# Cross-attention and mixture of experts: query stack used in place, SyncE's queue and the shared units reordered

### Which function is being tuned?

```python
# x: 8 x 100 x 256, ctx: 8 x 361 x 256, 16 heads of 16, 8 experts, top 2
x = x + xattn(layernorm(x), ctx, Wq, bq, Wk, bk, Wv, bv, Wo, bo)   # softmax(QK^T/4) V, output projection
h = layernorm(x)
scores = softmax(h @ router_w)
sel = top_k(scores + expert_bias, 2)
out_experts = sum over sel of score * swiglu(h, w1[e], w3[e], w2[e])
x = x + swiglu(h, sw1, sw3, sw2) + out_experts
```

### What was edited?

`qst_all` and the copies into `qst` go. The query stack is loaded for one half of the batches into `qst[half]`, with room for the shift rows, and matmuls read it there; `xT_part`, the scratch tiles and `yb` are laid out anew. SyncE, not ScalarE, issues the weight loads; in an iteration it stores both halves of the keys and loads weights before it loads the stacks. The layer norm after attention comes in five groups instead of four, the first routing round starts in the last but one iteration. GpSimd splits the weights of experts 0 to 5 and the shared ones; for experts 6 and 7 VectorE makes the low part. Two shared units run ahead of the routed blocks and six behind. The maxima are written with a stride of two.

```diff
-        qst_all = place(middle, "qst_all", [STACK, H, NT], BF16)
+        qst = [place(middle, "qst0", [ROWS, H, HALF], BF16)]
...
+        qst_at = take(2 * H * HALF)
+        qst.append(place(qst_at, "qst1", [ROWS, H, HALF], BF16))
...
-        LN2 = [range(HB), range(HB, B - 2), range(B - 2, B - 1), range(B - 1, B)]
+        LN2 = [range(0, 2), range(2, HB), range(HB, B - 2), range(B - 2, B - 1), range(B - 1, B)]
+        X2 = [range(HB), range(HB, B - 2), range(B - 2, B - 1), range(B - 1, B)]
-        FRONT = 5
+        FRONT = 2
...
+        def queries(b, first, last, heads):
+            cols = slice(b.n % HB * SQ, (b.n % HB + 1) * SQ)
+            return qst[b.n // HB][first:last, heads, cols]
...
             def load_shift(b, m):
                 sp.wait_ge(s_mt_ev, KC * b.n + m + 1)
-                sp.dma_start(qst[b.odd][STACK:ROWS, m * HM:(m + 1) * HM, :], mts[m][:, :]).then_inc(d_shift[b.odd][m], 16)
+                sp.dma_start(queries(b, STACK, ROWS, slice(m * HM, (m + 1) * HM)), mts[m][:, :]
+                             ).then_inc(d_shift[b.odd][m], 16)
...
+            def load_weights(e):
+                if e < 3:
+                    sp.wait_ge(s_wkv_lo, 2)
+                    sp.wait_ge(s_bias, 1)
+                    sp.wait_ge(d_q[1], 16 * KC)
+                elif e < 5:
+                    sp.wait_ge(s_s_mm, TC * G * HB)
+                elif e == 5:
+                    sp.wait_ge(s_ct_mm, KC * B)
+                    sp.wait_ge(s_kp, KC * B)
+                elif e < E:
+                    sp.wait_ge(s_s_mm, TC * G * (B - E + e + 1))
...
-            def iteration(i, load=True, first=False):
+            def iteration(i, weights):
                 load_shift(i, 1)
-                if first:
+                if i.n == 0:
                     stack_q_parts(1)
-                if load:
+                store_k(i.plus(2), 0)
+                if i.n + 3 < B:
                     load_ctx(i.plus(3))
-                store_k(i.plus(2), 0)
+                store_k(i.plus(2), 1)
+                load_weights(weights)
                 stack_k(i.plus(2), 0)
                 load_shift(i.plus(1), 0)
-                store_k(i.plus(2), 1)
                 stack_k(i.plus(2), 1)
 
             load_shift(at(0), 0)
-            iteration(at(0), first=True)
-            for n in range(1, B - 3):
-                iteration(at(n))
-            iteration(at(B - 3), load=False)
+            for n, e in enumerate((E, 0, 1, 2, 3, 4)):
+                iteration(at(n), e)
             load_shift(at(B - 2), 1)
+            load_weights(5)
+            store_rows(LN2[0])
+            store_rows(LN2[1])
             load_shift(at(B - 1), 0)
             load_shift(at(B - 1), 1)
+            load_weights(6)
...
-            def stack_q(b, m):
-
-                if not (isinstance(b.pair, int) and b.n < 2):
-                    act.wait_ge(s_s_mm, TC * (G * (b.n - 2) + G // KC * (m + 1)))
-                heads = slice(m * HM, (m + 1) * HM)
-                act.activation(qst[b.odd][0:STACK, heads, :],
-                               qst_all[:, heads, bass.ds(b.n * SQ, SQ)], ACT.Copy).then_inc(s_qst, 1)
...
             query(1)
-            load_weights(E)
-            act.wait_ge(d_qst[0], 16 * STACK // HD)
-            stack_q(at(0), 0)
-            stack_q(at(0), 1)
-            stack_q(at(1), 0)
...
             xn2_transposes(2)
             transpose_sums(at(B - 1))
+            transpose_heads(at(B - 1), (s_o_ev, B - 1 + O0))
+            ranks(0)
+            attn_out(at(B - 1))
             pe.wait_ge(s_w, 1)
-            pe.wait_ge(s_exp, TC * G * B + EXP0)
             up(0)
-            transpose_heads(at(B - 1), (s_o_ev, B - 1 + O0))
-            attn_out(at(B - 1))
             up(1)
-            ranks(0)
             xn2_transposes(3)
             hidden_transposes(0)
-            up(2)
             logits_of(2)
             hidden_transposes(1)
-            down(0)
+            ids(0)
             logits_transposes(1)
-            up(3)
-            ids(0)
-            ranks(1)
-            hidden_transposes(2)
+            down(0)
             down(1)
+            ranks(1)
             ids(1)
-            up(4)
             block_rows()
-            hidden_transposes(3)
-            down(2)
...
-                ve.tensor_reduce(negm[:, h:h + 1], bank[banks[h]][0:SQ, 0:SK], AX_X, ALU.max,
+                ve.tensor_reduce(negm[:, h:h + 1, 0], bank[banks[h]][0:SQ, 0:SK], AX_X, ALU.max,
...
+            def weights_lo_of(e):
+                ve.wait_ge(s_w_hi_act, e - 5)
+                for upper, lower, raw in weight_parts(e):
+                    ins = ve.tensor_tensor(lower, raw, upper.bitcast(F32), ALU.subtract)
+                ins.then_inc(s_w, 1)
```

More of the change, by code:

```diff
@@ L142, in xattn_ffn @@
         middle = wb_at + 3 * ONE
-        qst_all = place(middle, "qst_all", [STACK, H, NT], BF16)
-        cx = [place(middle + 2 * H * NT + i * 4 * TC * D, f"cx{i}", [P, TC, D]) for i in range(2)]
-        kf = place(middle + 2 * H * NT + 8 * TC * D, "kf", [P, KC, SK])
+        qst = [place(middle, "qst0", [ROWS, H, HALF], BF16)]
+        cx = [place(middle + 2 * ONE + i * 4 * TC * D, f"cx{i}", [P, TC, D]) for i in range(2)]
+        kf = place(middle + 2 * ONE + 8 * TC * D, "kf", [P, KC, SK])
         kst = [place(wb_at + (6 + i) * ONE, f"kst{i}", [ROWS, H, SKP], BF16) for i in range(2)]
@@ L152, in xattn_ffn @@
                    for i in range(2)]
-        work = part_at
+        xT_part = [[sb(f"xT_part0_{i}", [P, KC, HALF], F32R) for i in range(2)],
+                   [place(part_at + i * 4 * KC * HALF, f"xT_part1_{i}", [P, KC, HALF], F32R) for i in range(2)]]
+        work = part_at + 8 * KC * HALF
+        sil = [place(work + i * 4 * F, f"sil{i}", [P, F]) for i in range(2)]
+        yr = [place(work + 8 * F + i * 4 * D, f"yr{i}", [P, D]) for i in range(YB)]
+        yc = [place(work + 8 * F + (YB + i) * 4 * D, f"yc{i}", [P, D]) for i in range(2)]
+        qst_at = take(2 * H * HALF)
+        qst.append(place(qst_at, "qst1", [ROWS, H, HALF], BF16))
+        work = qst_at
         xTb = [[place(work + (2 * i + j) * 4 * KC * P, f"xTb{i}_{j}", [P, KC, P], F32R) for j in range(2)] for i in range(XB)]
@@ L158, in xattn_ffn @@
         hid = [place(work + i * 4 * F, f"hid{i}", [P, F]) for i in range(2)]
[L159 to L164, removed]
+        kr_at = take(2912 + 4384 + 2 * 4 * TC * H * 2 * HD)
         kr = place(kr_at, "kr", [P, KC, SK])
@@ L167, in xattn_ffn @@
         place_onehot = place(kr_at, "place_onehot", [SQ, B * TOPK, P], BF16)
-        qst_at = take(2 * 2 * H * SQ + 2 * 4 * TC * H * 2 * HD)
-        qst = [place(qst_at + i * 2 * H * SQ, f"qst{i}", [ROWS, H, SQ], BF16) for i in range(2)]
-        vaug_at = qst_at + 4 * H * SQ
+        logitsT = place(kr_at + 4096, "logitsT", [E, NT])
+        vaug_at = kr_at + 2912 + 4384
         vaug = [place(vaug_at + i * 4 * TC * H * 2 * HD, f"vaug{i}", [P, TC, H, 2 * HD]) for i in range(2)]
-        logitsT = place(qst_at, "logitsT", [E, NT])
         block_onehot = place(vaug_at, "block_onehot", [SQ, B * TOPK, 2, VB], BF16)
         block_hit = place(vaug_at + 4 * B * TOPK * VB, "block_hit", [SQ, 12, VB], BF16)
-        yb = place(qst_at, "yb", [SQ, B, TOPK, D])
+        yb = place(kr_at, "yb", [SQ, B, TOPK, D])
         probs_at = take(2 * 4 * TC * GQ)
@@ L424, in half_batches, with tokens, weight_parts @@
             return range(half * HB, half * HB + HB)
+        def tokens(part, c, first, last):
+            half = first // HALF
+            return xT_part[half][part][:, c, first - half * HALF:last - half * HALF]
+        def queries(b, first, last, heads):
+            cols = slice(b.n % HB * SQ, (b.n % HB + 1) * SQ)
+            return qst[b.n // HB][first:last, heads, cols]
+        def weight_parts(e):
+            w, raw = (ws, ws_raw) if e == E else (wb, wb_raw)
+            i = 0 if e == E else e
+            down = [t[:, i, 2 * UP:EW].rearrange("p (c k n) -> p c k n", c=FC, k=2) for t in (w, raw)]
+            return ((w[:, i, 0:UP], w[:, i, UP:2 * UP], raw[:, i, UP:2 * UP]),
+                    (down[0][:, :, 0, :], down[0][:, :, 1, :], down[1][:, :, 1, :]))
         @block.sync
@@ L466, in stack_q_parts, with store_rows @@
                     for k in range(copies):
-                        sp.dma_start(qst_all[first + k:first + copies * HD:copies, :, cols],
+                        sp.dma_start(qst[half][first + k:first + copies * HD:copies, :, :],
                                      q_dram[part, :, cols].rearrange("(h d) t -> d h t", d=HD)).then_inc(d_qst[half], 16)
                     first += copies * HD
-            def load_shift(b, m):
-                sp.wait_ge(s_mt_ev, KC * b.n + m + 1)
-                sp.dma_start(qst[b.odd][STACK:ROWS, m * HM:(m + 1) * HM, :], mts[m][:, :]).then_inc(d_shift[b.odd][m], 16)
+            def load_weights(e):
[10 more added lines that the diff above has]
```

(183 more changed lines are left out.)

84 lines of the change are left out of this document (35 added, 49 removed).

### What does the profiler show before the change?

How to read it: one execution, slowest core, us unless ns; L and a number is a source line. 1 busy time by engine, 2 the same in 40 slices (tenths; PEclk the granted TensorE clock), 3 DMA queues, 4 the chain that set the end, 5 groups by cost and what they waited for, 6 DMA issues and landing times.

```text
span 324.5 us, 6255 instructions
## 1 busy us (share of the span) xinstructions
PE 234.6 (72%) x2150; PEld 184.1 (57%) x2150; DVE 203.6 (63%) x543; ACT 142.7 (44%) x342; POOL 133.8 (41%) x148
## 2 busy tenths in 40 slices
PE   0397337197597869978896698768184999999930
PEld 0286215176566658766874476545153888888720
DVE  4856346156277676848579588486964566556575
ACT  1265221176284738557386237445211355455410
POOL 8563200040083642909251055922407357775410
PEclk9999956789799989979798779987755799999995
DMA  6609998896776967687626944410002213232035
GB/s 151 185 34 200 165 203 182 147 169 127 139 201 118 238 127 138 170 143 140 119 66 118 229 144 122 129 37 13 0 0 68 65 56 104 66 101 75 5 110 193
DMA packets 41484, 38.93 MB, mean 120 GB/s; under 512 B 4785, under 2 KB 37565, under 8 KB 41454
## 3 DMA queue, kind: packets, MB, share of 16 engines
q1 hardware_dynamic: 32190, 27.19, 41.6%
q10 hardware_dynamic: 7344, 7.08, 8.0%
q0 software_dynamic: 1920, 4.27, 4.6%
HBM read 29.50 MB, written 9.92 MB: 121 GB/s over the span
## 4 chain that ended last, share of the span: by engine, by line
PE 41%; DMA 26%; DVE 17%; SPq 6%; issue 3%; ACT 3%; POOL 2%; ACTq 1%; POOLq 0%; DVEq 0%
PE bank L1236 12%; DMA k_parts<-kp 10%; DMA qst<-mts 9%; PE bank L923 4%; PE bank L1259 3%; PE bank L968 3%; SPq L450 3%; PE bank L941 3%; DMA x_all<-in_x_dram 2%; PE bank L952 2%; DVE negm L1371 2%; PE bank L976 2%; PE bank L1263 2%; PE bank L1246 2%; DVE xn L1351 2%
## 5 line engine op out<-in xcount | busy, mean ns | idle before, releaser
L1371 DVE TENSOR_REDUCE negm<-bank 100x1 f32<-100x361 f32 x128 | 63.3, 527 | 55.4 <-PE bank L952 54.7
L726 ACT ACTIVATE probs<-bank 128x400 f32<-128x400 f32 x96 | 44.2, 506 | 37.1 <-PE bank L968 37.1
L590 POOL TENSOR_TENSOR kr<-kf,kp 128x361 f32<-128x361 f32 x16 | 13.6, 853 | 93.1 <-ACT kp L691 93.1
L952 PE MATMUL bank<-kst,qst 112*100 112x361 bf16 x128 | 40.6, 370 | 12.9 <-issue 8.6
L968 PE MATMUL bank<-qst,kst 115*128 115x100 bf16 x384 | 32.9, 219 | 21.3 <-DMA qst<-mts 19.7
L968 PEld LDWEIGHTS bank<-qst,kst 115*128 115x128 bf16 x384 | 24.2, 104 | 31.5 <-DMA qst<-mts 21.3
L1236 PE MATMUL bank<-w_experts,xTb 128*128 x120 | 32.6, 409 | 0.4 <-issue 0.4
L619 POOL TENSOR_TENSOR w_experts<-w_experts_raw,w_experts 128x1024 fp32r<-128x1024 f32 (+1 forms) x16 | 29.2, 1846 | 9.0 <-ACT w_experts L761 8.5
L646 POOL DMA_INDIRECT expert_rows<-yr,row_out x20 | 20.2, 1008 | 18.9 <-DVE yr L1611 15.0
L640 POOL DMA_INDIRECT xg<-xn_rows,row_in x20 | 20.6, 1030 | 16.7 <-DVE row_in L1584 10.9
L941 PE MATMUL bank<-wkv_part,ct_part 128*128 128x256 f32 x144 | 26.2, 332 | 0.5
(11 more groups left out here) (180 smaller groups left out, 468.9 us busy)
## 6 DMA issues: line engine op xcount, KB each, us to landing
kst<-k_parts SPq DMA_DIRECT2D x32, 270.8 KB, 5.1
w_experts_raw<-in_L_ffn_w_dram ACTq DMA_DIRECT2D x24, 256.0 KB, 5.6
k_parts<-kp SPq DMA_DIRECT2D x16, 270.8 KB, 4.4
qst_all<-q_parts SPq DMA_DIRECT2D x14, 200.0 KB, 6.5
cx<-in_ctx_dram SPq DMA_DIRECT2D x8, 256.0 KB, 5.9
yb<-expert_rows SPq DMA_DIRECT2D x8, 200.0 KB
kst<-k_parts SPq DMA_DIRECT2D x16, 90.2 KB, 5.6
q_parts<-qp SPq DMA_DIRECT2D x4, 300.0 KB, 6.1
```

Source lines behind the costliest of these rows:

```text
L726: act.activation(probs[g % 2][:, c, :], s_bank[c][:, 0:GQ], ACT.Exp, scale=SCALE).then_inc(s_exp, 1)
L952: pe.matmul(bank[banks[h]][0:SQ, 0:SK], qst[b.odd][0:STACK, h, :], kst[b.odd][0:STACK, h, 0:SK], start=True, stop=True).then_inc(s_m_mm, 1)
L1371: ve.tensor_reduce(negm[:, h:h + 1], bank[banks[h]][0:SQ, 0:SK], AX_X, ALU.max, negate=True).then_inc(s_m_rd, 1)
```

### How long did it take before?

| | before |
|---|---|
| median of 3 runs | 324.1 us (324.0 to 329.07) |
| profiled execution, time and span | 326.33 us, 324.5 us |
| mean granted TensorE clock | 0.872 |
| busy PE, VectorE, ScalarE, GpSimd | 234.6, 203.6, 142.7, 133.8 us |
| chain of waits by engine | PE 41%, DMA 26%, VectorE 17%, SyncE's queue 6% |

### Did it help?

New time over old: 1.029, so slower.

The changed kernel takes 333.4 us (median of 4 runs, 330.18 to 335.81) against 324.05 us: a ratio of 1.029, with a 95% interval of 1.016 to 1.042. It is slower, by 1.6 to 4.2%. The profiled execution has a span of 331.5 us (before 324.5), a granted TensorE clock of 0.857 (0.872) and DMA at 23%, PE at 38%, SyncE's queue at 9% of the chain of waits (26%, 41%, 6%).

A forecast was written before the change was run, and what follows sets the result against it. Bound up to about 190 us by transport of key and query stacks, later by PE, from 210 to 250 us by VectorE's routing chain; 324.1 - 4 - 9 - 4 + 1.5 = 308.6, taken as 309 us, range 299 to 320.

The forecast's parts named there:

- attention, -9: Attention: storing both key halves before the wait saves about 4 us in each of three rounds, 9 us after the weights' share.
- Rival named in the prediction: Attention: small shift rows queue behind 0.79 MB of weights, 26 us over six batches against gains of 17: 333 us; slower 0.08.
- Start, -4: 38 to 68 us: shared weights leave the busy DMA stretch, 3 us counted; ScalarE's query stack copies vanish, 1 us.
- Route to the experts, -4: VectorE's chain before the experts: three shared units and up(0) leave, routing starts earlier, two experts' weight splits join; net 4 us.
- End, +1.5: After the routed units: three more shared units hide in scatter and the 5.48 us expert-row reload, but outlast it by 1.5 us.

### Why was the prediction wrong?

The prediction said 309 us, from a shorter start (-4), a shorter attention (-9), a shorter route to the experts (-4) and a slightly longer end (+1.5), with 299 to 320 us as the range and a chance of 0.08 for slower. The kernel took 333.4 us against 324.05.

**Main cause.** The weight loads stand at the wrong place in SyncE's queue. In each of six iterations SyncE waits for GpSimd's second key split and then issues, back to back, the second key store, 0.79 MB of weights, the key stack and the shift row: 1.71 MB ahead of a row of 4.7 KB. The next iteration needs both the stack and the row, and the row landed 7.2 us after its issue in one turn read in full (5.3 us in the kernel before). The scores of batches 1 to 5 started 21.3 us apart instead of 19.0. Moving nothing but the weight loads to the head of the iteration, in the same queue, where the DMA engines had been idle for some 5.5 us, brought 315.8 us (ratio 0.968 to the kernel before), against a ratio of 1.029 for the change as it is, and the batches came 17.0 us apart. Against that turn one with the weights at the head was 5.6 us shorter: 2.7 us by a quicker landing of the row, 1.3 by its earlier issue after the second store, and 1.6 by quicker work up to that store, where TensorE ran at a granted clock of 1.00 instead of 0.60 after idling 1.84 instead of 4.00 us. The Trainium skill (DMA: Bandwidth & Descriptors, section "Queues, rings and completion order") says that descriptors of one ring are consumed in order; the 7.2 us of the 4.7 KB row agree, but do not show this to be the reason: issued by ScalarE in a queue that held nothing else, such rows still took 2.0 to 8.4 us, 6.1 in the median, where rows without a burst took 1.9 us.

**The step that failed: attention, -9.** The prediction saw that storing both key halves before the stack loads takes the store's landing out of the round, counted about 4 us for each of three rounds, 12 us, and let the weights in the same queue take back 3. The wait did go: SyncE's wait for key stores, 57.9 us between 38 and 190 us, fell to 11.9. What failed is the price of the weights. First scores to the last output projection went from 151.1 to 166.7 us, +15.6 instead of -9; with the weights at the head of the iteration this part took 148.4 us, so their place cost 18.3 us and not 3. The gain was put too high as well: those 148.4 us are 2.7 less than before, not 12. In that run batches 1 to 4 gained 7.9 us against the kernel before, but batches 0, 5 and 6 gave back 6.3. Nothing was counted for the stack load having to follow GpSimd's second split: SyncE's wait for the splits rose from 17.5 to 65.3 us. With the weights at the head it was still 37.8 us and the kernel took 315.8 us, so this wait alone does not make the change a loss.

**A term that was left out.** Of these 15.6 us, 5.8 arose in batches 5 and 6, where the layer norm and the transposes of the first four batches now stand ahead of the scores of batch 6. TensorE waits there once for the layer norm in the changed kernel (waits from 169 to 196 us: total us, times, longest):

```profile
PE bank L1059 <- DVE xn L1343: 5.2, 1, 5.2
```

L1059 are those transposes. This price remains with the weights at the head of the iteration: 39.8 us for these two batches against 35.4 before, with a wait of 6.3 us at the same place. That it is owed to the order of the layer norm and not to something else in these two batches is read from the traces and was not tried by itself.

**Rival named in the prediction.** It was that small shift rows queue behind the weights: 4.4 us in each of six batches, 26 us, against gains of 17, which gives 333 us. The direction and the place were right, and so was the price of a batch: 21.3 us with the weights in the burst and 17.0 with the weights at the head are 4.3 apart, though only part of that is the row's landing. That the total fell on the measured time is luck: by the spans (324.5 us before, 331.5 with the change, 313.9 with the weights at the head) the place of the weights cost 17.6 us and not 26, and the gains without it were 10.6 us and not 17 (from which 3 us for the weights had been taken off already). And the shift row is only half of it: with the rows issued by ScalarE in a queue of their own the kernel still took 331.8 us (ratio 1.020), because TensorE then waited 13.7 us for the key stack, which stood behind the same weights.

**Start, -4.** Measured -2.4: the first scores began at 61.6 instead of 64.0 us. The shared weights did leave this stretch (issued at 71.7 instead of 34.5 us), but the DMA engines stayed 96% busy from 38 to 68 us, at 161 instead of 177 GB/s; why they moved less was not looked into.

**Route to the experts, -4.** Measured -8.3: from the last output projection to the first routed unit 26.4 instead of 34.7 us. The direction was right and the size half of the true one. That part of the saving is routing work done earlier, which attention paid for, fits the 5.8 us above; no run took the parts of this saving apart.

**End, +1.5.** Measured +4.6. The change leaves four shared units to start when the last routed one is done, and the sums begin 13.0 us after it, where the reload of the expert rows had released the last of them 11.2 us after it: 1.8 us, close to the forecast 1.5. The other 2.8 us were overlooked: before, the sums of the first batches ran while later rows were still landing, so that five sums stood behind the last landing on the chain; now all eight, 0.92 us apart, wait for the last shared unit.

### What carries over to other kernels?

When a reorder removes a wait from a queue, follow the queue to the next wait and ask which transfers are released together there: here a row of 4.7 KB took 7.2 us to land behind a burst and 1.9 us without one, and the key stack in the same burst was as late. Price the burst by what its lateness sets off too: after 4.00 us of idling TensorE ran its next stretch at a granted clock of 0.60. Put bulk loads that nobody awaits where the DMA engines are idle, which the busy share in slices shows, and not just ahead of a transfer that the next step needs. A queue of its own for the one late transfer did not help here: the rows still took 6.1 us to land in the median, and the key stack stayed in the burst.

### What was not expected of the hardware?

A queue of its own was not the cure in either direction: with the shift rows in ScalarE's queue the kernel took 331.8 us (ratio to the kernel before 1.020), with the weights there 324.0 us (0.993), and with the weights only moved within SyncE's queue 315.8 us (0.968). The Trainium skill (DMA: Bandwidth & Descriptors, section "Issuing engines are not separate DMA queues") says that DMAs of all engines end on the same 16 DMA engines and interleave; these three times agree, and so do the 6.1 us that a row in ScalarE's own queue took in the median. It adds that issuing elsewhere only saves issue time; here the issue cost time where it went, some 1.7 us of ScalarE's queue ahead of an exponential on the chain.
